# Two of five projections and all value products moved to earlier slots of a fast-weight stage's hand-written schedule

## The chip, the cores and the metric

The kernel runs on one core of a Trainium2 chip. The metric is the device time of one execution in microseconds (us). The core has a matmul engine (PE, TensorE; the rows show its weight loads as PEld), a vector engine (DVE), an activation engine (ACT, ScalarE), GpSimd (POOL) and DMA queues, here fed by SyncE (SP). Each engine takes its instructions in the order of its own program, and waits on semaphores that others raise.

## The reference

The whole program is an audio tower of four layers on `x` of 64 x 250 x 24, from which 64 sequences of 246 steps and 128 features come. The change lies in the attention part of the third layer, a fast-weight (delta rule) scan with 8 heads of 64 features. In the reference:

```python
normed = (x - mu) / jnp.sqrt(var + 1e-05) * ln_gamma + ln_beta
qkvb = (normed @ W_slow.T).reshape(slen, bsz, H, 5 * D + 2)
q, k, v, rk, rv, beta, rbeta = jnp.split(qkvb, [D, 2 * D, 3 * D, 4 * D, 5 * D, 5 * D + 1], axis=-1)
q, k, rk = softmax(q), softmax(k), softmax(rk)
beta, rbeta = sigmoid(beta), sigmoid(rbeta)
def fw_step(W, inp):
    qt, kt, vt, bt = inp
    v_old = jnp.einsum('bhij,bhj->bhi', W, kt)
    W = W + (bt * (vt - v_old))[..., :, None] * kt[..., None, :]
    z = jnp.einsum('bhij,bhj->bhi', W, qt)
    return (W, z)
_, z = jax.lax.scan(fw_step, W0, (q, k, v, beta))
```

The scan runs over 64 steps (here `slen` is 64), for 246 independent columns. A second, recurrent scan with `rk`, `rv` and `z` follows, in a stage of its own (`recur_stage`), which the change doesn't touch.

## The kernel before

The program is a sequence of stages, one after the other. `delta_stage` does the projections, the softmaxes and the first scan. It doesn't step through the 64 steps: for each column and head it sets up a triangular 64 x 64 system and solves it by repeated squaring, with two chains beside each other, k = 0 (tiles named `B0`) and k = 1 (`B1`), one for the scan's values and one for those of the recurrent scan.

A **pair** is two of the 246 columns, 123 pairs in all. `step_of(base, solves, preps)` writes the programs of all engines for a run of pairs: a first call only prepares pair 0, a hardware loop of 6 iterations then solves 20 pairs while it prepares the 20 that follow, and a last call solves 3 and prepares 2. Between iterations all engines meet.

The work of one pair is laid on 28 **slots**, 14 for each of the pair's two halves (`G`, four heads each). In a half the slots hold, alternately, a **head** (a squaring step, 16 products of 64 x 64 operands on PE into `pM` and `pS`) and a **tail** (8 products into `pT`, which finish the half before). Slots 0, 2, 4, 6, 8, 10, 12 and 13 are heads (k = 0, 1, 0, 1, 0, 1, 0, 1), slots 1, 3, 5, 7, 9 and 11 tails, and slots 14 to 27 repeat this for the second half. A head is followed by ACT's copy of `pS` (two activations, L2475), by DVE's read of `pM` (`read_head`, L2525) and, except in the last level, by ACT's copy of `pM` (L2478), which waits for DVE's read. The next head of the same k needs both. After the last head with k = 0 of a half comes the outer product of the half before (`delta_az`), whose result DVE copies to `Z` (L2541).

Beside the job of a slot, tables say which piece of the preparation of the next pair an engine does in that slot, after the job:

- `PROJ_AT`: slot to projection j (PE, a 128 x 512 product into one of two banks `gp`, each as two matmul instructions). `PROJ_READ` is one slot later: ACT copies it to `QK` (L2489). Projections 0 to 2 are q, k and rk, 3 and 4 the two sets of values. `free(p, n)` makes a projection wait until the bank's last content but one has been copied.
- `MAX_AT`, `EXP_AT`, `SUM_AT`: the softmaxes of q, k and rk in slots 2 to 4 (DVE maxima, L2563, then GpSimd subtracts them, L2510), 5 to 7 (ACT exponentials, L2493) and 7 to 9 (DVE sums, L2577, each awaited); at the end of slot 9 DVE inverts and scales the sums (L2580 to L2586), and GpSimd scales the keys (L2512).
- `VAL_AT`: DVE multiplies values by `beta` into `first[k][g]` (L2572), the right side of the next system. In a slot it stands behind the job and the maxima and ahead of the sums.
- `TURN_AT`, `GRAM_AT`, `MASK_AT`: PE transposes the keys (L2452, slots 16 to 18; ACT copies them to `KT`, L2497), forms their products (slots 19 to 24), and DVE masks them (L2595, L2597).

The wait of a value product is for all five projections' copies (`NE` is 8 copies a pair):

```python
dve.wait_ge(s_e, NE * p + 5)
dve.wait_ge(s_be, p + 1)
if solves:
    dve.wait_ge(s_dv[vk], SQ * (2 * p + vg) + 1)
```

Of the kernel before, what the change touches and what calls it, by code (L numbers as in the profile page):

```python
# [2280 lines left out]
def delta_stage(nc, c, xT, wslow, kr, ur, zz):  # L2281
# [8 lines left out]
    with Stage(nc, "delta") as st:  # L2290
# [48 lines left out]
        HALF = [slice(0, 64), slice(64, 128)]  # L2339
        NM, NG_, NE, NV = 10, 14, 8, 4  # L2340

        PROJ_AT = {0: 0, 1: 1, 2: 2, 11: 3, 12: 4}
        TURN_AT = {16: 0, 17: 1, 18: 2}
        GRAM_AT = {19: 0, 20: 1, 21: 2, 22: 3, 23: 4, 24: 5}
        PROJ_READ = {s + 1: j for s, j in PROJ_AT.items()}
        TURN_READ = {s + 1: j for s, j in TURN_AT.items()}
        MASK_AT = {s + 1: j for s, j in GRAM_AT.items() if j < 5}
        MASK_AT[27] = 5
        MAX_AT, EXP_AT, SUM_AT = 2, 5, 7
        VAL_AT = {14: (0, 0), 15: (1, 0), 18: (0, 1), 19: (1, 1)}  # L2350
        MASKED = [2, 4, 5, 7, 9, 10]

        def entries(pairs):
# [13 lines left out]
        def step_of(base, solves, preps):  # L2367
# [3 lines left out]
            with st.step() as block:  # L2371
                @block.tensor
                def _(pe):
# [44 lines left out]
                    def free(p, n):  # L2418

                        if n >= 10:  # L2420
                            pe.wait_ge(s_m, NM * p + MASKED[n - 10])
                        elif n >= 2:
                            pe.wait_ge(s_e, NE * p + n - 1)
                        elif p:
                            pe.wait_ge(s_m, NM * p)
# [3 lines left out]
                    for p, n, job in work:  # L2429
# [7 lines left out]
                        if p >= preps:  # L2437
                            continue
                        if n in PROJ_AT:
                            j = PROJ_AT[n]  # L2440
                            free(p, j)
# [73 lines left out]
                def _(dve):  # L2515
# [27 lines left out]
                    for p, n, job in work:  # L2543
# [16 lines left out]
                        if n - MAX_AT in range(3):  # L2560
                            j = n - MAX_AT
                            dve.wait_ge(s_e, NE * p + 1 + j)
                            V.tensor_reduce(mx[:, rows_of(j)], third(j), AX.X, ALU.max).then_inc(s_mx, 1)  # L2563
                        if n in VAL_AT:
                            vk, vg = VAL_AT[n]
                            dve.wait_ge(s_e, NE * p + 5)
# [1515 lines left out]
def build_audio_tower(nc, a, out):  # L4082
# [14 lines left out]
    with Stage(nc, "const") as st:  # L4097
# [38 lines left out]
        ln_stage(nc, c, "ln4", hB, xn, xn2T, of("L2_attn")("ln_gamma", "ln_beta"))  # L4136
        slow_weights_stage(nc, c, a["L2_attn_W_slow"], wslow, a["L2_attn_W_out"], wout)
        delta_stage(nc, c, xn2T, wslow, kr, ur, zz)
        recur_stage(nc, c, kr, ur, zz, hs)
        delta_out_stage(nc, c, hs, wout, xn, hB, hA)  # L4140
# [30 lines left out]
```

## Time and profile before

| | |
|---|---|
| time, median of 3 runs | 18226.99 us (18225.19 to 18230.0) |
| profiled execution | 18230.0 us, its span 18228.0 us |
| mean granted PE clock over the span | 0.782 of full speed |
| busy over the span | PE 13070.7 us (72%), DVE 10572.6 (58%), ACT 6554.5 (36%), POOL 2261.8 (12%) |
| `delta_stage`, steps over the pairs | 5676 to about 9900 us |
| ACT in 5676 to 9900 | 2771.43 us busy |
| DVE in 5676 to 9900 | 2595.16 us busy |

The times of instructions are of the one profiled execution, in us from the start of its span. The span is from the first instruction to the last; the execution's own time is 2 us longer.

### The profile page before, as it was taken

The numbers are of one execution on the slowest core, as the hardware profiler recorded it, in microseconds if no ns is written. First come the engines' busy times: TensorE is split into PE (matmuls) and PEld (weight loads), VectorE is DVE, ScalarE is ACT, GpSimd is POOL, SyncE is SP. The second block draws the span as 40 slices with busy tenths as digits, with TensorE's granted clock in tenths as the row PEclk, the third lists the DMA queues.
The fourth block names the chain that finished last, engine by engine and source line by source line (L and its number), as shares of the span: only waits on it lengthen the run. The fifth ranks groups of instructions, "written<-read, shape, count | busy, mean of one in ns | idle before, by whom it ended". The sixth has DMA issues, their size and how long they took to land. (4 is left out here: it accounts for less than half of the span.)

```text
span 18228.0 us, 593330 instructions
## 1 busy us (share of the span) xinstructions
PE 13070.7 (72%) x262069; PEld 10252.8 (56%) x262069; DVE 10572.6 (58%) x24424; ACT 6554.5 (36%) x16019; POOL 2261.8 (12%) x1394
## 2 busy tenths in 40 slices
PE   4607778770866999999997766776677676867777
PEld 3504566660544777777775555555555565645555
DVE  6451457774125666666666777666767645446664
ACT  3101236550213666666664221111112122345541
POOL 0038200003461111111111000000000000000001
PEclk9556568875867999999998766776687697967775
DMA  0313320121332111111112112201220152177652
GB/s 20 110 26 49 72 48 21 34 76 33 72 59 67 28 25 27 28 26 27 27 26 51 21 38 45 44 19 38 45 44 19 38 149 79 45 237 195 193 135 65
DMA packets 1835030, 1095.27 MB, mean 60 GB/s; under 512 B 1109166, under 2 KB 1763409, under 8 KB 1814481
## 3 DMA queue, kind: packets, MB, share of 16 engines
q1 hardware_dynamic: 1605063, 999.32, 22.7%
q0 software_dynamic: 227328, 57.19, 2.1%
q8 instruction: 2092, 34.28, 0.8%
q14 instruction: 547, 4.48, 0.1%
HBM read 569.43 MB, written 484.53 MB: 58 GB/s over the span
## 5 line engine op out<-in xcount | busy, mean ns | idle before, releaser
L2894 PE MATMUL recur_acc<-recur_U,recur_W 8*32 8x64 f32 (+4 forms) x49152 | 1406.2, 270 | 504.8 <-ACT recur_W L2816 429.9
L2894 PEld LDWEIGHTS recur_acc<-recur_U,recur_W 8*32 8x32 f32 (+4 forms) x49152 | 1071.1, 140 | 924.5 <-ACT recur_W L2816 741.8
L2945 DVE TENSOR_TENSOR recur_pr<-recur_K,recur_e 124x64 f32<-124x64 f32 (+60 forms) x1024 | 1282.0, 1252 | 395.8 <-ACT recur_e L2828 395.6
L2881 PE MATMUL recur_acc<-recur_R,recur_E 128*32 128x64 f32 x62976 | 1212.6, 233 | 243.2 <-issue 232.7
L2950 DVE TENSOR_REDUCE recur_dot<-recur_pr 124x1 f32<-124x64 f32 (+60 forms) x1024 | 1281.6, 1252 | 29.7
L2881 PEld LDWEIGHTS recur_acc<-recur_R,recur_E 128*32 128x32 f32 x62976 | 1078.3, 118 | 343.5 <-issue 288.1
L2816 ACT ACTIVATE recur_W<-recur_wT 128x256 f32<-128x256 f32 (+16 forms) x1024 | 336.1, 328 | 1969.9 <-PE recur_wT L2866 1968.8
L2866 PE MATMUL recur_wT<-const_ident,recur_w 128*128 128x128 f32 (+15 forms) x1536 | 480.8, 375 | 768.5 <-DVE recur_w L2954 762.1
L2475 ACT ACTIVATE delta_B1l<-delta_pS 64x256 f32<-64x256 f32 x1968 | 745.1, 379 | 704.5 <-PE delta_pS L2375 679.9
L2475 ACT ACTIVATE delta_B0l<-delta_pS 64x256 f32<-64x256 f32 x1968 | 745.6, 379 | 620.9 <-PE delta_pS L2375 600.5
L2510 POOL TENSOR_TENSOR delta_QK<-delta_QK,delta_mx 128x512 f32<-128x512 f32 x369 | 380.3, 1045 | 3038.1 <-DVE delta_mx L2563 3038.0
L2375 PE MATMUL delta_pM<-delta_B1l 64*64 64x128 f32 (+1 forms) x11808 | 740.7, 255 | 5.2 <-ACT delta_B1l L2478 4.3
L2375 PE MATMUL delta_gp<-delta_W,delta_xc 128*128 128x512 f32 x1230 | 698.0, 651 | 36.4 <-DVE delta_xc L2546 35.8
L2375 PE MATMUL delta_pM<-delta_B0l 64*64 64x128 f32 (+1 forms) x11808 | 715.6, 255 | 4.5 <-ACT delta_B0l L2478 3.6
L2375 PE MATMUL delta_gp<-delta_KT 64*64 64x64 f32 x11808 | 562.8, 223 | 183.4 <-ACT delta_KT L2497 143.5
L2866 PEld LDWEIGHTS recur_wT<-const_ident,recur_w 128*128 128x128 f32 (+15 forms) x1536 | 169.2, 144 | 932.6 <-DVE recur_w L2954 836.6
L2964 DVE SCALAR_TENSOR_TENSOR recur_H<-recur_acc,recur_ri,recur_H 124x64 f32<-124x64 f32 (+1 forms) x1024 | 284.9, 278 | 681.3 <-PE recur_acc L2894 674.0
L2828 ACT ACTIVATE recur_e<-recur_H,recur_mx 124x64 f32<-124x64 f32 x1008 | 346.8, 344 | 904.4 <-DVE recur_mx L2965 904.1
L2375 PEld LDWEIGHTS delta_pM<-delta_B1l 64*64 64x64 f32 x11808 | 600.7, 133 | 100.5 <-issue 88.8
L3188 POOL IOTA choice_ios<- 123x64 f32 x1 | 0.2, 185 | 5252.6 <-POOLq L78 5252.6
L2375 PEld LDWEIGHTS delta_pM<-delta_B0l 64*64 64x64 f32 x11808 | 581.1, 133 | 125.3 <-ACT delta_B0l L2478 98.9
L1207 POOL DMA_INDIRECT hB<-experts_y,experts_idx x256 | 619.3, 2419 | 100.6 <-issue 80.7
(620 smaller groups left out, 33946.8 us busy)
## 6 DMA issues: line engine op xcount, KB each, us to landing
scr<-rel_BD SPq DMA_DIRECT2D x128, 1288.0 KB
rel_sc<-scr SPq DMA_DIRECT2D x128, 861.0 KB
xnT<-ln_xT SPq DMA_DIRECT2D x64, 492.0 KB, 3.0
kr<-delta_QK SPq DMA_DIRECT2D x492, 64.0 KB, 2.3
ur<-delta_Uf SPq DMA_DIRECT2D x492, 64.0 KB, 2.2
zz<-delta_Z SPq DMA_DIRECT2D x492, 64.0 KB, 2.2
recur_K<-kr SPq DMA_DIRECT2D x64, 448.0 KB
recur_H<-zz SPq DMA_DIRECT2D x64, 448.0 KB
```

The source lines that it names most:

```text
L1207: nc.gpsimd.indirect_dma_start(acc[:, :], bass.IndirectOffsetOnAxis(ap=idx[:, e, 4 * q + t:4 * q + t + 1], axis=0), y[n % 3][:, t, :], Non ...
L2375: return nc.tensor.matmul(o, l, r, start=True, stop=True)
L2475: ins = nc.scalar.activation(new[h, :, 0, :], pS[k][HALF[1 - x], 0:4, :], ACT.Copy)
L2510: nc.gpsimd.tensor_tensor(third(j), third(j), mx[:, rows_of(j)].unsqueeze(2).to_broadcast([128, FH, FD]), ALU.subtract).then_inc(s_sh, 1)
L2816: nc.scalar.activation(W[a][0:r, 0:b].rearrange("p b (g x) -> p b g x", x=40)[:, :, :, 0:8], wT[a][0:r, 0:b].rearrange("p b (g x) -> p b g ...
L2828: nc.scalar.activation(e[a][0:cp], Hh[a][0:cp, t, :], ACT.Exp, bias=mx[a][0:cp, 0:1], accum_out=rs[a][0:cp, 0:1]).then_inc(s_ex[a], 1)
L2866: ins = nc.tensor.transpose(wT[a][0:8 * k, b, :], w[a][:, SC * b:SC * b + k, :].rearrange("p s k -> p (s k)"), c.ident[:])
L2881: nc.tensor.matmul(acc[a][32 * q:32 * q + 32, 0:FD], E[a][:, EQ * q + 32 * j:EQ * q + 32 * j + 32], R[a][:, m, :], start=(j == 0), stop=False)
L2894: ins = nc.tensor.matmul(acc[a][32 * q:32 * q + 32, 0:FD], W[a][0:8 * k, b, 160 * q + 32 * j:160 * q + 32 * j + 32], U[a][0:8 * k, 2 * (t ...
L2945: V.tensor_tensor(pr[0:cp, 0:n, :], K[a][0:cp, r0:r0 + n, :], e[a][0:cp, None, :].to_broadcast([cp, n, FD]), ALU.mult).then_inc(s_own[a], 1)
L2950: own[a](V.tensor_reduce(dot[a][0:cp, 0:n], pr[0:cp, 0:n, :], AX.X, ALU.add))
L2964: own[a](V.scalar_tensor_tensor(Hh[a][0:cp, t, :], acc[a][0:cp, 0:FD], ri[a][0:cp, 0:1], Hh[a][0:cp, t, :], ALU.mult, ALU.add))
```

## The change

Projections 3 and 4 (the values) move from slots 11 and 12 to slots 3 and 4, and with them, one slot later, ACT's copies of them, from slots 12 and 13 to slots 4 and 5. The four value products of DVE move from slots 14, 15, 18 and 19 to slots 7, 8, 16 and 17. Their number, their operands and their waits remain as they are.

```diff
-        PROJ_AT = {0: 0, 1: 1, 2: 2, 11: 3, 12: 4}
+        PROJ_AT = {0: 0, 1: 1, 2: 2, 3: 3, 4: 4}
         TURN_AT = {16: 0, 17: 1, 18: 2}
         GRAM_AT = {19: 0, 20: 1, 21: 2, 22: 3, 23: 4, 24: 5}
         PROJ_READ = {s + 1: j for s, j in PROJ_AT.items()}
...
         MAX_AT, EXP_AT, SUM_AT = 2, 5, 7
-        VAL_AT = {14: (0, 0), 15: (1, 0), 18: (0, 1), 19: (1, 1)}
+        VAL_AT = {7: (0, 0), 8: (1, 0), 16: (0, 1), 17: (1, 1)}
```

## Rows read from the trace of the kernel before

**Rows 1.** Busy time by stretch: start:end, length, then each engine, granted clock, DMA

```profile
5676.00:9900.00 4224.00, 3842.02 (x105042) 3090.11 (x105042) 2595.16 (x6890) 2771.43 (x6766) 720.22 (x492) 0.98 0.16 27
7000.00:7700.00 700.00, 638.96 (x17562) 515.17 (x17555) 431.45 (x1151) 461.58 (x1129) 117.08 (x80) 0.99 0.16 27
```

**Rows 2.** Waits of PE from 5676 to 9900: total, times, longest

```profile
PE delta_gp L2375 <- ACT delta_KT L2497: 143.5, 123, 1.2
...
PE delta_gp L2375 <- DVE delta_xc L2546: 35.8, 107, 7.1
PE delta_pT L2375 <- DVE delta_Z L2541: 32.6, 118, 1.1
```

**Rows 3.** PE in order of time: start, length, instruction, count, idle before

```profile
6983.64 1.10 PE L2375 MATMUL delta_gp<-delta_W,delta_xc 128*128 128x512 f32 x2 [0.24 <-DVE delta_xc L2546]
...
7016.92 1.10 PE L2375 MATMUL delta_gp<-delta_W,delta_xc 128*128 128x512 f32 x2 [0.43 <-DVE delta_xc L2546]
...
7021.69 0.62 PE L2375 MATMUL delta_pT<-delta_B1l 64*64 64x64 f32 x14
...
7023.09 0.57 PE L2375 MATMUL delta_pT<-delta_P,delta_B0l 64*64 64x64 f32 x14
...
7024.43 0.57 PE L2375 MATMUL delta_pT<-delta_P,delta_B1l 64*64 64x64 f32 x14
...
7027.18 0.63 PE L2375 MATMUL delta_pT<-delta_P,delta_B1l 64*64 64x64 f32 x16
7027.74 1.12 PE L2375 MATMUL delta_gp<-delta_W,delta_xc 128*128 128x512 f32 x2
7028.80 0.27 PE L2375 MATMUL delta_pM<-delta_B0l 64*64 64x64 f32 x2
...
7029.88 1.12 PE L2375 MATMUL delta_gp<-delta_W,delta_xc 128*128 128x512 f32 x2
7030.94 0.27 PE L2375 MATMUL delta_pM<-delta_B1l 64*64 64x64 f32 x2
...
7032.71 0.51 PE L2375 MATMUL delta_pT<-delta_B0l 64*64 64x64 f32 x10 [0.22 <-DVE delta_Z L2541]
...
7034.20 0.66 PE L2452 MATMUL delta_gp<-const_ident,delta_QK 128*128 128x128 f32 x4
```

**Rows 4.** ACT in the same pair, in order of time

```profile
7021.85 1.08 ACT L2489 ACTIVATE delta_QK<-delta_gp 128x512 f32<-128x512 f32 x2
7023.33 0.77 ACT L2475 ACTIVATE delta_B0l<-delta_pS 64x256 f32<-64x256 f32 x2 [0.40 <-PE delta_pS L2375]
...
7024.40 0.62 ACT L2493 ACTIVATE delta_QK<-delta_QK 128x512 f32<-128x512 f32 x1
...
7028.05 0.38 ACT L2478 ACTIVATE delta_B0l<-delta_pM 128x256 f32<-128x256 f32 x1
...
7029.68 0.38 ACT L2478 ACTIVATE delta_B1l<-delta_pM 128x256 f32<-128x256 f32 x1 [0.45 <-DVE delta_B1l L2525]
```

**Rows 5.** DVE in the same pair, in order of time

```profile
7025.44 0.68 DVE L2577 TENSOR_REDUCE delta_sm<-delta_QK 128x8 f32<-128x512 f32 x1
7026.15 0.42 DVE L2525 TENSOR_TENSOR delta_B0l<-delta_B0l,delta_pM 128x256 f32<-128x256 f32 x1
...
7028.53 0.30 DVE L2580 RECIPROCAL delta_sm<-delta_sm 128x24 f32<-128x24 f32 x1
...
7029.23 0.42 DVE L2525 TENSOR_TENSOR delta_B1l<-delta_B1l,delta_pM 128x256 f32<-128x256 f32 x1
...
7033.12 0.43 DVE L2572 TENSOR_TENSOR delta_B<-delta_QK,delta_sb 128x256 f32<-128x256 f32 x1
7033.46 0.41 DVE L2535 TENSOR_TENSOR delta_P<-delta_B0l,delta_pT 128x256 f32<-128x256 f32 x1
```

**Rows 6.** POOL in the same pair

```profile
7029.38 2.76 POOL L2512 TENSOR_TENSOR delta_QK<-delta_QK,delta_sm 128x1536 f32<-128x1536 f32 x1 [3.81 <-DVE delta_sm L2586]
```

**Rows 7.** Busy time by stretch around the meeting between two iterations, columns as before

```profile
7042.00:7044.00 2.00, 1.81 (x69) 1.81 (x71) 1.30 (x5) 0.38 (x2) 0.00 (x0) 1.00 0.31 50
...
7070.00:7072.00 2.00, 2.00 (x14) 1.15 (x9) 0.42 (x1) 1.07 (x3) 0.00 (x0) 0.50 0.01 4
```

## The prediction

> **What bounds the kernel now.** I began with the page's busy shares by slice, which name no single engine for the whole program, so I went to the stretches of the one stage that the change touches. It runs from 5676 to 9900, and PE is busy for 3842.0 of its 4224.0 us; in a stretch inside one loop iteration the share is 638.96 of 700.00, at a granted clock of 0.99 [rows 1]. So here PE is nearly full, and what the change is worth is read from the gaps that PE has or gets. The waits of PE come next [rows 2]: 143.5 us in 123 waits for the last copied key tile, 35.8 for `xc`, 32.6 for `Z`. None of the large ones lies in slots 2 to 13 of a pair.
>
> Then I read one pair in order of time on PE, ACT and DVE. I leave out the leading 70 of every time: 24.43 is 7024.43. The first projection of a pair starts at 7016.92, that of the pair before it at 6983.64, so a pair takes 33.28 us [rows 3]. A projection starts 1.06 us before what follows it (27.74 to 28.80). Where no projection lies between, a head and a tail take 1.34 together (tail at 23.09, next tail at 24.43), the tail 0.46 of it and the head 0.88; a tail in front of a projection takes 0.56, since the short matmuls then can't overlap with the next job. A projection thus costs PE some 1.2 us wherever it stands among heads and tails.
>
> What the reader is to see is what the two late projections cover. ACT's work on head B0 of slot 8 ends at 28.43 (28.05 and 0.38) [rows 4], and PE starts head B0 of slot 12, which needs it, at 28.80, after projection 3. DVE runs without a gap worth naming from the first sum at 25.44 to 29.23, when it at last reads head B1 of slot 10 [rows 5]; ACT waits for that read and copies at 29.68, to 30.06; PE starts head B1 of slot 13 at 30.94, after projection 4. Without the projections there PE would have stood still for both.
>
> **The change part by part.** No instruction is added or removed: 5 projections, 5 copies, 4 value products in each pair, as before. 122 pairs are prepared while another is solved (6 x 20 and 2); the very first preparation has no heads or tails beside it, and I cost it at nothing.
>
> *Projections 3 and 4 in slots 3 and 4.* Projection 3 needs the bank that ACT's copy 1 frees. The two copies start at 21.85 and together take 1.08 [rows 4], the first done at 22.45, so projection 3 starts at 22.51 and not at 22.30 (tail at 21.69 and 0.6): 0.2 of wait. Then projection 3 to 23.57, head B0 to 24.59, projection 4 to 25.64, tail, head, and the tail of slot 7 at 26.98, which was at 24.43: 2.55 late, which is two projections at 1.2 and the wait. From there PE alone would be at the tail of slot 11 at 29.66 (two head-tail couples of 1.34) and could start the head of slot 12 at 30.12.
>
> *ACT's copies 3 and 4 in slots 4 and 5, ahead of the three exponentials.* ACT takes its work in order. A head takes it 1.07 (23.33 to 24.40), a copy 0.54, an exponential about 0.6 [rows 4]. ACT starts 0.15 to 0.24 after PE has left a head (23.33 against 23.09). So: head of slot 4 from 24.74 to 25.81, copies 3 and 4 to 26.89, exponential 0 to 27.53, head of slot 6 to 28.60, exponentials 1 and 2 to 29.77, head of slot 8 to 30.93 with its last copy. Head B0 of slot 12 then starts at 30.99, a new stall of 0.87.
>
> *Value products in slots 7 and 8, ahead of sums 0 and 1.* The next DVE instruction starts 0.34 after a value product (33.12 and 33.46); a sum takes 0.71 with its own wait (25.44 to the head read 26.15), the reciprocal and the scaling 0.70 (28.53 to 29.23) [rows 5]. DVE in slots 7 to 10: from 27.65 tail 0.34, value 0.34, sum 0.71, head 0.34, value 0.34, sum 0.71, tail 0.34, sum 0.71, scaling 0.70, which gives 32.18 for the read of head B1 of slot 10, done at 32.60. The exponentials it needs are there at 27.5, 29.2 and 29.8, so DVE itself is the limit. ACT copies at 32.63 to 33.01 and PE starts head B1 of slot 13 at 33.07. PE had finished slot 12 with its outer product at about 32.05 (30.99, 0.52 and 0.56), so this stall is 1.02. Of the 4.53 us of this chain (27.65 to 32.18) the two value products are 0.68.
>
> *The sum of slots 0 to 13.* Head B1 of slot 13 goes from 30.94 to 33.07: 2.13. The head of slot 14 waits a further 0.2 for ACT's copy of slot 12, which now stands behind the late copy; the wait for `Z` ahead of the tail of slot 15 (0.22 in the wait's row at 32.71 [rows 3]) then falls away. That tail comes at 34.62 where it was at 32.71: 1.91 late.
>
> *What slots 14 to 27 give back.* Nothing that I find. The DVE products that leave slots 14, 15, 18 and 19 and those that come to 16 and 17 stand beside no wait of PE. GpSimd's scaling starts with the scaled sums (before: 29.38, 2.76 long [rows 6]), now at about 32.3 to 35.1, and the first transposition, before at 34.20 [rows 3], is due at 36.1: the cover shrinks from 2.1 to 1.0, and were it gone, PE would wait for what is lacking. The wait for the last key tile, 1.17 a pair, depends on the head of slot 18, the transpositions and ACT behind them, all moved together. SP's stores wait for `Z` and the scaled keys and move with them.
>
> A pair with nothing to solve ahead of it (the first of each loop iteration) lacks the tails, so ACT and DVE are nearer to the bound; worked the same way from its rows I get 2.3. Sum: 116 x 1.91 = 222, 6 x 2.3 = 14, together 235 us. Against the profiled execution's own 18230.0 this is 18465; the median of the runs shown is 3 us less, so 18462.
>
> *Bounds.* Below: if DVE's chain didn't bind and only ACT's did, slot 13 would start at the outer product's end, 32.05, 1.1 late, and 0.9 of it would reach slot 15: 110 us, 18337. A gain inside this case is excluded, since both stalls start from a PE that is 2.4 us later in slot 5. Above: if all of both projections' 2.4, the 0.2 at the bank and 0.3 at slot 14 stayed, 2.9 a pair: 354 us, 18581.
>
> **A row against a page: the clock.** PE's granted clock is 1.00 inside a loop iteration, through waits of 1.17 us, and falls to 0.50, which is 1.2 GHz, at the meeting between iterations, where PE has nothing to do; in the stretch from 7070 to 7072 PE is at work again and the clock still 0.50 [rows 7]. By these rows, two new stalls of about 0.9 and 1.0 leave the clock at 2.4 GHz. The Trainium skill ("TensorE: Matmul & The Clock Gate", HAM oscillation — how this bites in real kernels) warns that short idles between groups of matmuls, if frequent, can make the clock swing between its two levels. By that rule the case is the rival below and not my sum; the trace of before, with its idles of 1.17 and 0.30 us close together, does not show it.
>
> **Rivals.** *It is hidden (same).* PE's work is equal, PE is 91% busy, so the pair could stay at 33.28. It would need ACT's and DVE's chains to end before PE comes, by 0.9 at slot 12 and 1.0 at slot 13. Time: 18227. Against it: DVE had 0.9 to spare at slot 13 (30.06 against 30.94), and loses 0.68 of that to the value products and the rest, and more, to the projections that no longer stand ahead.
>
> *It is faster.* The relief of ACT in slots 12 and 13 and of DVE in 14 to 19 shortens the waits there: all of the 32.6 us for `Z` and a quarter of the 143.5 for the key tile would go, 68 us, 18159. It decides only if DVE's sums end at least 2.1 us earlier than I have them, that is with hardly any chain at all. For it: the `Z` wait is real and DVE's values stand near it. Against: PE's order, not DVE, sets when the key tile's wait begins.
>
> *The clock falls.* Each pair would then spend some 4 us at 1.2 GHz, which I estimate from the 2 us of full work at 0.50 after a meeting, twice over [rows 7], 2 us more: 235 and 244, 18706. For it: PE's share falls to about 0.87. Against: the rows above.
>
> **How the numbers follow.** The forecast has 0.80, hidden 0.08, faster 0.07, the clock 0.05. A time within 0.2% (36 us) of 18227 is about what can't be told from no change. Slower is then 0.85, same 0.08, faster 0.07. The range, 18330 to 18580, is the forecast's own between its two bounds and leaves out the three others, 0.2.
>
> **What would show it.** In the changed profile: PE idle ahead of head B0 of slot 12 and head B1 of slot 13, about 0.9 and 1.0 us 122 times, put down to ACT; 0.2 ahead of projection 3 put down to ACT's copy; DVE without idle from slot 7 to 10; the pair at about 35.2; the key tile's wait unchanged near 143; the same clock; no other stage moved. I am wrong if PE has no new idle in slots 12 and 13, if ACT's or DVE's instructions stand in another order than I listed, or if the key tile's wait takes back or adds some hundred us.

## The result and the profile after

The changed kernel takes 18496.94 us (median of 4 runs, 18490.13 to 18520.3) against 18226.09 before (18225.06 to 18230.0): ratio 1.0152, 95% interval 1.0139 to 1.0166, 271 us slower. The forecast was 18462 (235 us slower than the runs shown then), in a range from 18330 to 18580. The profiled execution took 18509.24 us, its span is 18507.2, 279 us longer than the span before.

All of it is in `delta_stage`. The copies of `xc`, one for each pair, are its clock: by their first and last start the pairs went from 4149.4 us (5678.4 to 9827.8) to 4433.8. The stage behind, `recur_stage`, has its `recur_R` products from 10482.9 to 15036.8, 4553.9 us, and had them from 10206.3 to 14762.7 before, 4556.4.

From the after kernel, DVE's instructions on `delta_xc` (length min/median/max, first and last start); then busy time by stretch (start:end, length, PE, PEld, DVE, ACT, POOL, granted clock, DMA share, GB/s):

```profile
L2546 DVE COPY delta_xc<-delta_X x123: 266/268/281, 5667.5 to 10101.3; 128x128 f32 x120, 128x128 f32<-128x128 f32 x3
```

```profile
5665.00:10175.00 4510.00, 3900.59 (x105042) 3110.45 (x105042) 2607.94 (x6889) 2739.74 (x6766) 724.30 (x492) 0.98 0.15 25
...
7044.00:7046.00 2.00, 1.49 (x65) 1.35 (x62) 1.97 (x5) 1.92 (x6) 0.00 (x0) 1.00 0.04 8
7046.00:7048.00 2.00, 0.87 (x44) 0.74 (x38) 1.82 (x8) 0.88 (x3) 1.01 (x1) 1.00 0.00 0
```

PE has as many instructions as before [rows 1] and a busy time 59 us longer (3900.59 against 3842.02, in stretches that also hold the stage's ends); the rest of the loss is idle time. The longer busy time lies in every pair. Here are ten pairs inside one iteration, before and then after, with as many PE instructions and the same clock (columns as above):

```profile
5837.89:6169.27 331.38, 310.01 (x8544) 249.98 (x8540) 210.28 (x562) 225.22 (x550) 58.54 (x40) 1.00 0.16 27
```

```profile
5839.26:6192.89 353.63, 314.16 (x8544) 250.75 (x8540) 211.22 (x561) 222.60 (x550) 58.88 (x40) 1.00 0.15 26
```

Of the 2.2 us that a pair loses there, 0.4 is busy time: the busy time is the union of the instructions, so they overlap less than they did. The tail of slot 11, for one, takes 0.56 in front of projection 3 before [rows 3], and now ends after its full 0.63 with a stall behind it. The other 1.8 are idle time. The waits of PE in the stage say where:

```profile
PE delta_gp L2375 <- ACT delta_KT L2497: 143.2, 123, 1.2
PE delta_pM L2375 <- ACT delta_B1l L2478: 140.3, 129, 1.1
...
PE delta_pM L2375 <- ACT delta_B0l L2478: 66.4, 122, 1.1
...
PE delta_pM L2375 <- ACT delta_B0l L2475: 34.5, 116, 0.4
```

The first is the old wait for the key tile, unchanged [rows 2]. The other three are new but for some 8 us, and the old 32.6 us for `Z` have shrunk to 7.6: 140.3 and 66.4 are the stalls of slots 13 and 12, 34.5 that of slot 14.

One pair on PE, in order of time. Its first projection starts at 7031.54, where the pair of before has 7016.92 [rows 3], so 14.62 is to be taken off to compare:

```profile
7031.54 1.10 PE L2375 MATMUL delta_gp<-delta_W,delta_xc 128*128 128x512 f32 x2 [0.24 <-DVE delta_xc L2546]
...
7037.11 1.13 PE L2375 MATMUL delta_gp<-delta_W,delta_xc 128*128 128x512 f32 x2
7039.19 1.12 PE L2375 MATMUL delta_gp<-delta_W,delta_xc 128*128 128x512 f32 x2
...
7041.64 0.57 PE L2375 MATMUL delta_pT<-delta_P,delta_B1l 64*64 64x64 f32 x14
...
7045.45 0.27 PE L2375 MATMUL delta_pM<-delta_B0l 64*64 64x64 f32 x2 [0.51 <-ACT delta_B0l L2478]
...
7047.73 0.27 PE L2375 MATMUL delta_pM<-delta_B1l 64*64 64x64 f32 x2 [1.13 <-ACT delta_B1l L2478]
7048.72 0.33 PE L2375 MATMUL delta_pM<-delta_B 64*64 64x128 f32 x2 [0.30 <-ACT delta_B0l L2475]
...
7049.62 0.60 PE L2375 MATMUL delta_pT<-delta_B0l 64*64 64x64 f32 x14
...
7066.90 1.10 PE L2375 MATMUL delta_gp<-delta_W,delta_xc 128*128 128x512 f32 x2 [0.24 <-DVE delta_xc L2546]
```

Projections 3 and 4 stand early, the tail of slot 7 starts at 41.64, and then PE waits at slots 12, 13 and 14. The pair takes 35.36. ACT and DVE in the same pair show for what:

```profile
7040.40 1.08 ACT L2489 ACTIVATE delta_QK<-delta_gp 128x512 f32<-128x512 f32 x2
7041.35 0.64 ACT L2493 ACTIVATE delta_QK<-delta_QK 128x512 f32<-128x512 f32 x1
...
7045.02 0.38 ACT L2478 ACTIVATE delta_B0l<-delta_pM 128x256 f32<-128x256 f32 x1
...
7047.29 0.38 ACT L2478 ACTIVATE delta_B1l<-delta_pM 128x256 f32<-128x256 f32 x1 [1.10 <-DVE delta_B1l L2525]
7047.70 0.77 ACT L2475 ACTIVATE delta_B0l<-delta_pS 64x256 f32<-64x256 f32 x2
```

```profile
7042.65 0.42 DVE L2572 TENSOR_TENSOR delta_B<-delta_QK,delta_sb 128x256 f32<-128x256 f32 x1
7042.99 0.68 DVE L2577 TENSOR_REDUCE delta_sm<-delta_QK 128x8 f32<-128x512 f32 x1
...
7044.04 0.42 DVE L2572 TENSOR_TENSOR delta_B<-delta_QK,delta_sb 128x256 f32<-128x256 f32 x1
...
7046.84 0.42 DVE L2525 TENSOR_TENSOR delta_B1l<-delta_B1l,delta_pM 128x256 f32<-128x256 f32 x1
```

ACT's copy for the head of slot 12 ends at 45.40 and PE starts at 45.45. DVE has no idle from 42.31 until its read of head B1 of slot 10 at 46.84, which waits behind both value products and three sums; ACT, idle for 1.10 on its account, copies to 47.67, and PE starts slot 13 at 47.73. Before, the same read stood at 29.23 of its pair [rows 5], now at 32.22.

### The profile page after: what moved, and what is told of

The parts are those of the page before. It is cut to its first block and busy times, and to the rows that moved or that the text cites. A ratio compares the mean times of both kernels' runs of the same rounds, so it can differ in the third digit from the quotient of the medians.

```text
span 18507.2 us, 593329 instructions
## 1 busy us (share of the span) xinstructions
PE 13100.1 (71%) x262069; PEld 10249.8 (55%) x262069; DVE 10585.8 (57%) x24424; ACT 6518.6 (35%) x16019; POOL 2265.2 (12%) x1394
## 5 line engine op out<-in xcount | busy, mean ns | idle before, releaser
L2375 PE MATMUL delta_pM<-delta_B1l 64*64 64x128 f32 (+1 forms) x11808 | 737.2, 255 | 140.8 <-ACT delta_B1l L2478 140.3
L2375 PE MATMUL delta_pM<-delta_B0l 64*64 64x128 f32 (+1 forms) x11808 | 720.8, 256 | 66.5 <-ACT delta_B0l L2478 66.4
L2375 PE MATMUL delta_gp<-delta_KT 64*64 64x64 f32 x11808 | 563.5, 224 | 183.7 <-ACT delta_KT L2497 143.2
L2375 PE MATMUL delta_pM<-delta_B 64*64 64x128 f32 x7872 | 548.1, 278 | 136.1 <-issue 87.5
```

The lines of the kernel that those rows point to most:

```text
L2375: return nc.tensor.matmul(o, l, r, start=True, stop=True)
```

## The experiments

All ratios are against the kernel before, run beside the experiment on the same chip; its median was 18313.67 us beside the first four kernels (projections alone, values alone, one projection, transpositions), 18286.69 beside the next four and 18254.05 beside the last. Absolute times of different sets are therefore not compared, ratios and the stage are. "Stage" is the time from the first to the last `xc` copy, 4149.4 before and 4433.8 in the changed kernel; "pair" the usual distance of two such copies, 33.09 and 35.36.

### The projections alone

```diff
-        PROJ_AT = {0: 0, 1: 1, 2: 2, 11: 3, 12: 4}
+        PROJ_AT = {0: 0, 1: 1, 2: 2, 3: 3, 4: 4}
```

> Projections 3 and 4 in slots 3 and 4 as in the changed kernel, the value products left in slots 14, 15, 18 and 19. Theory of the record (the pair waits for the chain ACT exponentials, DVE sums, DVE read of head B1 of slot 10, ACT's copy, PE's head of slot 13): two value products of 0.34 us leave this chain, so the head of slot 13 starts 0.68 us earlier than in the changed kernel; a pair takes about 34.7 us instead of 35.36 (33.09 before), the kernel 18226 + 122 x 1.6 = about 18421, ratio 1.0107. The stall ahead of the head of slot 12, which ACT alone sets, stays near 0.5 us a pair. Rival A (only the moved cover counts, the value products ride in DVE's idle time): 18497, as the changed kernel. Rival B (the value products are the cause): 18226.

Measured: 18515.38 us, ratio 1.0106 (1.0089 to 1.0122), pair 34.73, stage 4368.2. The waits of slots 12, 13 and 14 in one pair:

```profile
7030.24 0.27 PE L2375 MATMUL delta_pM<-delta_B0l 64*64 64x64 f32 x2 [0.51 <-ACT delta_B0l L2478]
7031.88 0.27 PE L2375 MATMUL delta_pM<-delta_B1l 64*64 64x64 f32 x2 [0.49 <-ACT delta_B1l L2478]
7032.87 0.33 PE L2375 MATMUL delta_pM<-delta_B 64*64 64x128 f32 x2 [0.30 <-ACT delta_B0l L2475]
```

Only the stall of slot 13 has become shorter, by 0.64 (1.13 to 0.49). So of the stage's 284 us, 219 come from the projections and 66 from the move of the value products; the next run shows that the two of the second half are worth nothing, which leaves the two ahead of the sums. Both rivals of this run fall.

### The value products of the second half alone

```diff
-        VAL_AT = {14: (0, 0), 15: (1, 0), 18: (0, 1), 19: (1, 1)}
+        VAL_AT = {14: (0, 0), 15: (1, 0), 16: (0, 1), 17: (1, 1)}
```

> Only the value products of the second half move, from slots 18 and 19 to 16 and 17; the projections stay in slots 11 and 12 (the products of the first half can't come ahead of them). Theory: no wait of PE hangs on them, 18226 within 20 us. Rival: DVE's read of the head of slot 16 and the tail of slot 17 are delayed by 0.34 us and PE waits for them, up to 122 x 0.34 = 41 us more; or the wait for the key tile shrinks, some us less.

Measured: 18313.56 us, ratio 0.9999 (0.999 to 1.0009), pair 33.09, stage 4154.1. No effect.

### One projection early

```diff
-        PROJ_AT = {0: 0, 1: 1, 2: 2, 11: 3, 12: 4}
+        PROJ_AT = {0: 0, 1: 1, 2: 2, 3: 3, 12: 4}
```

> Projection 3 in slot 3, projection 4 left in slot 12, value products as before. Theory: ACT's and DVE's chain is late by the one projection and by ACT's copy 3 ahead of the exponentials; worked out from the rows, the head of slot 12 starts about 1.6 us later than before (stall of about 1.4), projection 4 then still covers the second stall; a pair about 34.5, the kernel about 18226 + 122 x 1.4 = 18400, with most of the loss in one stall ahead of the head of slot 12. Rival (cover is lost in proportion): half of the two-projection case, about 18320, and the stall ahead of slot 12 at most 0.7.

Measured: 18512.4 us, ratio 1.0107 (1.009 to 1.0124), pair 34.65, stage 4349.4. PE's waits in one pair, at slots 10 and 12:

```profile
6999.32 0.33 PE L2375 MATMUL delta_pM<-delta_B1l 64*64 64x128 f32 x2 [0.35 <-ACT delta_B1l L2478]
...
7001.55 0.27 PE L2375 MATMUL delta_pM<-delta_B0l 64*64 64x64 f32 x2 [0.67 <-ACT delta_B0l L2478]
```

One projection costs what two cost (200 of 219 us of the stage). That the loss would be in one stall of 1.4 was wrong: it is 0.35 and 0.67, both for ACT; the rest of the pair's 1.56 is mostly busy time, as in the changed kernel. The rival had the stall of slot 12 right (at most 0.7), but not the time, so a loss in proportion is ruled out.

### Projections 3 and 4 behind the exponentials

```diff
-        PROJ_AT = {0: 0, 1: 1, 2: 2, 11: 3, 12: 4}
+        PROJ_AT = {0: 0, 1: 1, 2: 2, 8: 3, 9: 4}
```

> Projections 3 and 4 in slots 8 and 9, behind the exponentials and ahead of the head of slot 10; value products as before. Theory: they stretch PE's way to slots 12 and 13 without being ahead of the exponentials and the sums, so the two large stalls stay away (slot 12 at no wait, slot 13 about 0.1 late); only ACT's copy 4 in slot 10 now stands ahead of its copy of the head of slot 12 and delays slot 14 by some 0.5 to 0.7: pair 33.1 to 33.7, ratio 1.000 to 1.004. Rival (a projection must stand right ahead of the waiting head to cover it): the same loss as in slots 3 and 4, pair 34.7, ratio 1.0106.

Measured: 18352.45 us, ratio 1.0039 (1.0026 to 1.0051), pair 33.72, stage 4231.7. PE's waits in the stage:

```profile
PE delta_gp L2375 <- ACT delta_KT L2497: 143.4, 123, 1.2
PE delta_pM L2375 <- ACT delta_B0l L2475: 95.3, 123, 0.9
```

The stalls of slots 12 and 13 are gone, though no projection stands in front of either; what is left is slot 14's, 0.77 a pair, behind ACT's copy in slot 10, as expected. A projection need not stand right ahead of the waiting head to cover it. Behind the exponentials it covers; ahead of them, in slot 3, it delays. The slots between were not tried, and this place too costs the stage 82 us against the kernel before.

### ACT's copies behind the exponentials

```diff
-        PROJ_AT = {0: 0, 1: 1, 2: 2, 11: 3, 12: 4}
+        PROJ_AT = {0: 0, 1: 1, 2: 2, 3: 3, 4: 4}
...
-        PROJ_READ = {s + 1: j for s, j in PROJ_AT.items()}
+        PROJ_READ = {1: 0, 2: 1, 3: 2, 12: 3, 13: 4}
```

> Projections 3 and 4 in slots 3 and 4, but ACT's copies of them in slots 12 and 13, as before, so behind the exponentials; value products as before. Theory: ACT has 1.08 us less ahead of its work on the head of slot 8, so the stall of 0.51 ahead of the head of slot 12 goes; the head of slot 13 waits for DVE's sums, which this does not touch, so its stall grows by the same 0.5 and the pair stays at 34.7 (ratio 1.0106, as with the projections alone). Rival (ACT's copies are the cause): pair 34.2 or less, ratio 1.007 or less.

Measured: 18508.01 us, ratio 1.0121 (1.0105 to 1.0138), pair about 34.8 (34.73 with the projections alone), stage 4366.2. One pair:

```profile
7004.12 0.27 PE L2375 MATMUL delta_pM<-delta_B0l 64*64 64x64 f32 x2 [0.38 <-ACT delta_B0l L2478]
7005.85 0.27 PE L2375 MATMUL delta_pM<-delta_B1l 64*64 64x64 f32 x2 [0.58 <-ACT delta_B1l L2478]
```

The pair stayed, as the theory has it, but not for its full reason. The stall of slot 12 shrank by 0.13 and not by 0.51: with the copies gone, ACT sat idle for 0.86 until the head of slot 6, which itself comes late, and only then did exponentials 1 and 2. So what PE does early delays ACT by the head's lateness, even where ACT's own copies are out of the way.

### The value products behind the sums

```diff
-        VAL_AT = {7: (0, 0), 8: (1, 0), 16: (0, 1), 17: (1, 1)}
+        VAL_AT = {10: (0, 0), 11: (1, 0), 16: (0, 1), 17: (1, 1)}
```

> The changed kernel with the two value products of the first half in slots 10 and 11, behind the sums and behind DVE's read of the head of slot 10, instead of slots 7 and 8. Theory: what counts is that they stand ahead of that read; behind it they are out of the chain, so the pair takes 34.7 us as with the projections alone (34.73 measured there, 35.36 in the changed kernel), ratio 1.0106. Rival: any value product in the first half delays DVE's later reads and the wait for Z: 35.3, ratio 1.015.

Measured: 19029.35 us, ratio 1.0401 (1.0383 to 1.0418), stage 4888.7, pairs mostly of 38.7 and 39.7 in turn. This missed by far, and neither expectation had it. In order, a row of GpSimd, one of DVE and one of PE in the same pair, then PE's clock around it (columns as above):

```profile
7036.97 2.76 POOL L2512 TENSOR_TENSOR delta_QK<-delta_QK,delta_sm 128x1536 f32<-128x1536 f32 x1 [4.87 <-DVE delta_sm L2586]
```

```profile
7037.15 2.85 DVE L2572 TENSOR_TENSOR delta_B<-delta_QK,delta_sb 128x256 f32<-128x256 f32 x1
```

```profile
7041.15 0.48 PE L2375 MATMUL delta_pM<-delta_B 64*64 64x128 f32 x2 [2.75 <-DVE delta_B0l L2525]
```

```profile
7036.00:7038.00 2.00, 1.45 (x67) 1.31 (x70) 1.90 (x7) 1.48 (x5) 1.03 (x1) 1.00 0.03 8
7038.00:7040.00 2.00, 0.40 (x28) 0.26 (x20) 2.00 (x2) 1.18 (x4) 1.72 (x1) 1.00 0.00 0
7040.00:7042.00 2.00, 0.85 (x20) 0.88 (x22) 1.67 (x6) 0.00 (x0) 0.00 (x0) 0.76 0.00 0
7042.00:7044.00 2.00, 2.00 (x48) 2.00 (x42) 0.42 (x1) 0.78 (x3) 0.00 (x0) 0.50 0.29 48
```

A value product that takes 0.42 elsewhere took 2.85: it starts 0.18 after GpSimd's scaling and ends 0.27 after it. DVE's next reads come 2.4 late, PE waits 2.75 at slot 14, and then the clock falls from 1.00 to 0.50, which is 1.2 GHz, while PE is already at work again. The head of slot 14 takes until 43.19, when ACT reads it, 2.04 us, where it took 1.2 in the changed kernel (48.72 to 49.89). So the pair loses twice, and the pairs of this trace tell the two apart. I call a pair inner when it is neither the first of a run nor the one with the meeting behind it; each kernel has 108. Here 5 inner pairs kept a clock of 1.00 and took 37.17 us (median), 2.4 more than with the projections alone, for the wait. The other 103 had a mean clock of about 0.96 (53 pairs, 38.76 us) or 0.91 (50 pairs, 39.74 us): 1.6 or 2.6 more, for the clock.

### GpSimd's scaling cut

To see whether GpSimd holds the value product, its scaling was cut to 2 of 24 head slices, and in a second kernel to 12, which leaves the others unscaled; all else as in the kernel just above.

```diff
-nc.gpsimd.tensor_tensor(qk, qk, sm[:].unsqueeze(2).to_broadcast([128, 3 * FH, FD]), ALU.mult)
+nc.gpsimd.tensor_tensor(qk[:, 0:2], qk[:, 0:2], sm[:, 0:2].unsqueeze(2).to_broadcast([128, 2, FD]), ALU.mult)
```

> The values-behind-sums kernel, with GpSimd's scaling cut to 2 of the 24 head slices of q, k and rk (the other 22 stay unscaled, so its output is not the reference's). In that kernel the value product of slot 10 took 2.85 us while GpSimd's scaling of 2.76 us ran beside it, and the pair 39.7 instead of 34.7. Theory: the product, which reads two SBUF operands, is held until GpSimd's operation ends; with a scaling of about 0.3 us the product takes 0.4 to 0.5 and the pair 34.6 to 34.9. Rival (the product is slow for another reason, such as reading QK just after the sums): it stays at 2.85 and the pair at 38 or more.

> The same with GpSimd's scaling cut to 12 of the 24 head slices (the other 12 stay unscaled, the output is not the reference's). Theory of the hold: GpSimd takes about 1.4 us, the value product of slot 10 about 1.4 to 1.5, the pair between the two others, some 36 to 37. Rival: no dependence on the length, 2.85 or 0.42.

Measured, one execution each: 18489.91 us with 2 slices (stage 4376.8, pair 34.82) and 18727.19 with 12 (stage 4624.4, pairs of 35.89 and of 37.52, as below). First the kernel with 2 slices, GpSimd and DVE, then that with 12:

```profile
7036.52 0.40 POOL L2512 TENSOR_TENSOR delta_QK<-delta_QK,delta_sm 128x128 f32<-128x128 f32 x1 [4.88 <-DVE delta_sm L2586]
```

```profile
7036.71 0.50 DVE L2572 TENSOR_TENSOR delta_B<-delta_QK,delta_sb 128x256 f32<-128x256 f32 x1
```

```profile
7025.63 1.48 POOL L2512 TENSOR_TENSOR delta_QK<-delta_QK,delta_sm 128x768 f32<-128x768 f32 x1 [4.88 <-DVE delta_sm L2586]
```

```profile
7025.81 1.57 DVE L2572 TENSOR_TENSOR delta_B<-delta_QK,delta_sb 128x256 f32<-128x256 f32 x1
```

The product takes 0.50, 1.57 and 2.85 us beside a scaling of 0.40, 1.48 and 2.76: it starts some 0.2 us behind it and ends some 0.3 behind its end, so its length is GpSimd's. Without the hold, the value products behind the sums cost next to nothing (34.82 against 34.73 with the projections alone), so it is their place ahead of DVE's read that costs 0.63 in the changed kernel. The Trainium skill ("SBUF — State Buffer", Who interferes with whom) says that a DVE instruction with two SBUF inputs contends with a GpSimd instruction that reads SBUF, and that the loser blocks for the whole instruction; the three lengths agree. With 12 slices there are two kinds of pairs, with the same waits of 0.52, 0.48 and 1.46 at slots 12, 13 and 14. One of each, next to each other:

```profile
7585.70:7621.59 35.89, 31.28 (x854) 25.08 (x854) 22.17 (x58) 22.16 (x55) 4.60 (x4) 1.00 0.15 25
7621.59:7659.10 37.51, 33.03 (x857) 26.71 (x854) 22.21 (x58) 22.29 (x55) 4.60 (x4) 0.95 0.14 24
```

Of the 108 inner pairs 39 kept the full clock and took 35.89 us (median), about what was expected; in 69 it fell for a while and they took 37.52. The same waits led to either, so the low clock costs 1.6 us in a pair, and whether it comes isn't told by the lengths of the waits alone.

### The transpositions earlier

The kernel before, with only this; the changed kernel with the same; and a third in which the first key product moves too.

```diff
-        TURN_AT = {16: 0, 17: 1, 18: 2}
+        TURN_AT = {14: 0, 15: 1, 16: 2}
```

> The kernel before with the three key transpositions in slots 14, 15 and 16 instead of 16, 17 and 18, so that ACT's last key copy stands ahead of its work on the head of slot 18. Theory (a PE gap is worth its length where nothing else waits): the wait of 1.17 us for the last key tile goes, GpSimd's scaled keys are there at 32.14 and the transposition of slot 14 is due at about 32.5; 122 x 1.1 = 134 us less, about 18092, ratio 0.993. Rival: GpSimd's scaling isn't done in time and PE waits for it instead, or the next wait (DVE's masks) takes it over: within 30 us of 18226.

Measured: 18114.15 us, ratio 0.9893 (0.9877 to 0.991), stage 3953.9, pairs of 31.3. PE's waits in the stage:

```profile
PE delta_gp L2375 <- DVE delta_xc L2546: 39.7, 110, 7.1
PE delta_gp L2375 <- DVE delta_B L2595: 33.5, 113, 0.3
...
PE delta_pT L2375 <- DVE delta_Z L2541: 7.6, 7, 1.1
```

The wait for the key tile is gone (143.5 us before, 0.8 in one pair now), and that for `Z` in all but the first pairs with it, since a transposition now stands between the head of slot 14 and the tail that needs `Z`. The gain is larger than expected, 196 us of the stage and not 134: the expectation left out `Z`, and PE's busy time fell too. Ten pairs inside one iteration, to compare with the 310.01 us of before:

```profile
5834.16:6148.34 314.18, 306.28 (x8544) 249.27 (x8540) 210.14 (x562) 224.82 (x550) 58.50 (x40) 1.00 0.17 29
```

No kernel of this study is faster beyond the noise. Run again, beside the one with the first key product moved:

> The kernel with the early transpositions again, on the same chip as the one above, to compare the two: pair 31.32, ratio 0.989.

Measured: 18058.22 us, ratio 0.9889 (0.9873 to 0.9906), stage 3952.1.

The changed kernel with these transpositions:

> The changed kernel with the transpositions in slots 14 to 16. Theory: the two effects lie in different slots; the transpositions took 1.77 us off the pair of the kernel before, here the wait for Z is already gone and GpSimd's scaled keys come late (some 0.1 to 0.5 after PE is ready in slot 14), so 1.2 to 1.5 off 35.36: pair 33.9 to 34.2, ratio 1.0045 to 1.006. Rival A (full sum): 33.6, ratio 1.003. Rival B (GpSimd becomes the bound and nothing is won): 35.3, ratio 1.015.

Measured: 18428.7 us, ratio 1.0078 (1.0062 to 1.0095), stage 4297.4, pair about 34.2. The pair is at the upper end of what was expected, the ratio above it. It gains 136 us of the stage against 196 in the kernel before, for two reasons. The wait for `Z` was no longer there to win, which is 25 of the 60. And PE's busy time hardly falls, by 0.4 us in ten pairs (from 314.16 to 313.72) where it fell by 3.7 in the kernel before, some 40 us over the stage.

The transpositions and the first key product:

```diff
-        GRAM_AT = {19: 0, 20: 1, 21: 2, 22: 3, 23: 4, 24: 5}
+        GRAM_AT = {18: 0, 20: 1, 21: 2, 22: 3, 23: 4, 24: 5}
```

> The kernel before with the transpositions in slots 14 to 16 and, in addition, the first key product in slot 18 instead of 19, so that DVE's masks of it are done before the third needs the bank. Theory: the wait of 0.30 us for DVE's mask (33.5 us in all with the early transpositions) goes as well: pair about 31.0 (31.32 with the transpositions alone), ratio 0.987. Rival: the product in slot 18 meets the wait for the last key copy, which stands there just ahead, and gives it back: ratio 0.989 or above.

Measured: 18064.35 us, ratio 0.9896 (0.988 to 0.9913), stage 3956.6. The rival won: the wait for DVE's mask is gone and one for the key tile has come in its place.

```profile
PE delta_gp L2375 <- ACT delta_KT L2497: 36.4, 123, 0.8
```

## Why the prediction was right, and where its sizes were off

The direction, the mechanism and the range held; the sum was 235 us for a stage that lost 284, and part of the difference is a slip in adding up. Step by step, with 14.62 taken off the times after:

- *The wait at projection 3.* Forecast start 22.51, measured 22.49 (7037.11).
- *Slot 7's tail.* Forecast 26.98, measured 27.02.
- *Slot 12, bound by ACT.* Forecast 30.99 with a stall of 0.87, measured 30.83 with 0.51. ACT started exponential 0 at 26.73 (7041.35) and not at 26.89; the other 0.2 is that I counted the stall from where the head could have overlapped the tail, and the trace from the tail's end. It didn't matter, since slot 13 waits longer: moving ACT's copies away changed the pair by less than 0.1.
- *Slot 13, bound by DVE.* Forecast 33.07, measured 33.11; DVE's read forecast at 32.18, measured 32.22. The stall is 1.13 against 1.02. That the two value products are 0.68 of it is shown by the projections alone: 0.64 of stall and 0.63 of the pair.
- *Slot 14.* This is the term that was missed, first by a slip. The prediction names three parts, 2.13 for the head of slot 13, 0.2 more at slot 14 and 0.22 of `Z` less, and gives 1.91; but that is 2.13 less 0.22, and the 0.2 was never added. By its own terms a pair loses 2.11, the tail of slot 15 comes at 34.82, and the sum is 116 x 2.11 and 14, 259 us. The rest is size. Before, the head of slot 14 started 0.51 behind that of slot 13 (30.94), at 31.45 (the row of before stands below this list). Now it starts 0.99 behind, at 34.10 (7048.72): 0.48 late and not 0.2. ACT's two copies of slot 12 ran from 33.08 to 33.85 (7047.70 and 0.77), and PE started only 0.25 after their end. Of this the tail got 0.36 back, the 0.22 of `Z` and 0.14 because it follows its head more closely (0.90 behind, where 1.26 included the wait), and came at 35.00. A steady pair thus lost 2.27 (33.09 to 35.36); with the scatter of the pairs, that is 42 us more than 1.91 a pair over the 114 that are not the first of a run, 23 of them by the slip.
- *The first pair of each iteration and the pure preparation.* From the starts of the `xc` copies the seven pairs with nothing solved ahead (I had counted six) lost 22 us together, 3.2 each where I had 2.3, and the preparation of pair 0, which I cost at nothing, 2.35 (26.37 to 28.72): without tails or heads beside it, the softmax simply starts behind two more projections. Together some 9 us.
- *Slots 14 to 27 give nothing back.* Right: the key tile's wait is 143.2 against 143.5, and the second-half value products are worth nothing (ratio 0.9999).
- *The clock.* It stayed at 1.00 across the new stalls in 106 of the 108 inner pairs (as in the stretches from 7044 to 7048 above), so its rival, which had it fall in each, did not come true. In two it fell, and they took 36.83 and 36.58 us; in the kernel before it fell in none. With the value products behind the sums, where a wait of 2.75 followed 0.51 and 0.48, it fell in 103, and with 1.46 in place of 2.75 in 69. So the argument from the rows of before, that waits of about 1 us leave the clock alone, held for all but two pairs, and would have failed for somewhat longer ones. The Trainium skill ("TensorE: Matmul & The Clock Gate", A second HAM failure mode: psum-queue depth-cycling) describes a kernel whose short idles between groups of matmuls were frequent enough to make the clock swing between its levels; the two kernels with the longer waits agree, and the changed one shows it in 2 pairs of 108.

The head of slot 14 in the kernel before:

```profile
7031.45 0.28 PE L2375 MATMUL delta_pM<-delta_B 64*64 64x128 f32 x2
```

In the changed kernel PE starts 0.25 us after ACT's copies at slot 14 and only 0.05 to 0.06 after those of slots 12 and 13. The head of slot 14 begins a new half, and its program has two waits more there than that of slots 12 and 13, for the masks and for the value products. Only in the first pair of a run does it lack them. With the projections in slots 8 and 9 slot 14 waits for ACT in that pair too; in order, a head of slot 14 with the two waits more and, in a first pair, one without:

```profile
7024.55 0.33 PE L2375 MATMUL delta_pM<-delta_B 64*64 64x128 f32 x2 [0.79 <-ACT delta_B0l L2475]
```

```profile
7112.52 0.33 PE L2375 MATMUL delta_pM<-delta_B 64*64 64x128 f32 x2 [0.59 <-ACT delta_B0l L2475]
```

ACT's copies ended at 7024.30 and 7112.47, so PE started 0.25 and 0.05 after them, and so it is in all seven first pairs of that trace. The 0.2 goes with the two waits, though what they wait for has long been done. What stays open is how they cost it, when it is ACT's copy that comes last.

## What to carry to other kernels

Work on a full engine is worth its place as well as its time: put it after the start of a long chain on the other engines and before that chain's end. Ahead of the start it delayed the chain and covered nothing (here 219 us for two projections, 200 for one alone, against 82 in the middle of the chain). Read in order of time what ends last at each head, and look for the wait that the aggregate shows once per pair, here 1.17 us for a tile copied behind other work: the three transpositions two slots earlier took 1.1% off the whole kernel, that wait and some overlap on PE together. A small instruction ahead of a late read cost nearly its full length (0.63 us for two of 0.34), and one moved beside another engine's long instruction may cost that one's.

## What the runs showed of the hardware

A DVE product of two SBUF operands that starts 0.2 us behind a GpSimd operation on SBUF takes as long as that one does: 0.50, 1.57 and 2.85 us beside 0.40, 1.48 and 2.76, and 0.42 alone. A DVE read with one operand in PSUM kept its length beside the same scaling: in the changed kernel the one at 7047.51 took 0.42 us while the scaling ran from 7046.99 to 7049.75:

```profile
7046.99 2.76 POOL L2512 TENSOR_TENSOR delta_QK<-delta_QK,delta_sm 128x1536 f32<-128x1536 f32 x1 [5.51 <-DVE delta_sm L2586]
```

```profile
7047.51 0.42 DVE L2525 TENSOR_TENSOR delta_B0l<-delta_B0l,delta_pM 128x256 f32<-128x256 f32 x1
```

The trace of before has the hold too, once, in the preparation of pair 0, where four value products took 4.00 us beside a scaling of 2.89; I had not read there.

The granted clock fell to 0.50 inside a pair in 103 of 108 inner pairs with waits of 0.51, 0.48 and 2.75 us close together, in 69 with 0.52, 0.48 and 1.46, in 2 with 0.51, 1.13 and 0.30 (the changed kernel), and in none with 0.52, 0.48 and 0.39 (the scaling of 2 slices). The same waits led to either, and the time at the low clock cost 1.6 us in the pairs with the scaling of 12 slices.

PE's start after ACT's last copy: 0.05 us at heads with the usual waits, 0.25 at heads with two waits more that had long been fulfilled.
